# Front and end of a retention and ternary FFN layer rewritten: fewer zero products, w1 from one product per tile, the last batch reordered

### What does this kernel compute?

```python
def _bitlinear(x, w_latent):
    scale = clip(mean(abs(w_latent), axis=1), 1e-05)
    tern = clip(round(w_latent / scale), -1.0, 1.0)
    return x @ (tern * scale).T

xn = _layernorm(x)
o = _retention(xn @ Wq, xn @ Wk, xn @ Wv)      # o_i = sum over j <= i of gamma^(i-j) (q_i k_j) v_j, by head
h = _bitlinear(xn, w_fc) + gate * (xn @ v.T @ fast_b.T @ u.T)
r = maximum(h, 0.0)
out = x + o @ Wo + _bitlinear(r * r, w_proj)
```

### What does the change do?

`keep_warm` becomes `zero_products(n, wide)`: before the first real product stand 12 of 32 x 32 with one column and 3 of 128 x 128 with 512 columns, and none stand between the rank product and the first transposes. The ternary matrix of w1 is made unscaled by two operations (`fc_below` on GpSimd, `fc_tern` on VectorE); ScalarE scales the identity by each tile's scales (`fc_diag`), and one product per tile gives the scaled transpose; the first k projection comes behind it. Wo's scaling on VectorE comes ahead of the first `low_xn(after)`. The last batch leaves the common body: its scores come after half of the second products of the batch before, its output product is one fp32 product with the unsplit Wo, in two halves of 256 tokens in two PSUM banks, and each half is finished and stored by itself.

```diff
@@ GpSimd
+            nc.gpsimd.tensor_scalar(neg_half[:, 0:NF], sums[:, 0:NF], -0.5 / D, -0.5 * MIN_SCALE, ALU.mult, ALU.min)
+            nc.gpsimd.tensor_scalar(half_scale[:, 0:NF], sums[:, 0:NF], 0.5 / D, 0.5 * MIN_SCALE, ALU.mult, ALU.max)
...
-                ins = nc.gpsimd.tensor_scalar(fc_below[:, t, :], fc_in[:, t, :], neg_half[:, t:t + 1],
-                                              neg_scale[:, t:t + 1], ALU.is_lt, ALU.mult)
-            ins.then_inc(fc_below_ready, 1)
+                nc.gpsimd.tensor_scalar(fc_below[:, t, :], fc_in[:, t, :], neg_half[:, t:t + 1], None,
+                                        ALU.is_lt).then_inc(fc_below_ready, 1)
...
             over_batches(pool, body)
+            for f in range(NF - 1):
+                low_square(last, f)
@@ ScalarE
+            def scale_ident(t):
+                nc.scalar.activation(fc_diag[:, t, :], ident, ACT.Copy,
+                                     scale=scale[:, t:t + 1]).then_inc(fc_diag_ready, 1)
+
+            act.wait_ge(consts_in, 16)
+            act.wait_ge(fc_step, 2)
+            scale_ident(0)
+            scale_ident(1)
             round_xn(first)
+            scale_ident(2)
+            scale_ident(3)
             act.wait_ge(q_ready, 1)
-            nc.scalar.activation(q_pair[0][:, 1, :], q_dec[0][:], ACT.Copy,
-                                 scale=pair_rows[:, 1:2]).then_inc(q_spread, 1)
-            copy_k(first)
+            for s in range(PAIR):
+                nc.scalar.activation(q_pair[0][:, s, :], q_dec[0][:], ACT.Copy,
+                                     scale=pair_rows[:, s:s + 1]).then_inc(q_spread, 1)
             act.wait_ge(w1_done, 1)
             nc.scalar.activation(w1_hi[:], ps_y[:], ACT.Copy).then_inc(w1_rounded, 1)
+            copy_k(first)
+            root(first.step(1))
             copy_k_tok(first, 0)
-            root(first.step(1))
             copy_k_tok(first, 1)
...
             act.wait_ge(wo_turned, 1)
+            nc.scalar.activation(wo_full[:], ps_y[:, 0:D], ACT.Copy)
             nc.scalar.activation(wo_hi[:], ps_y[:, 0:D], ACT.Copy).then_inc(wo_rounded, 1)
+            high_square(first, 2)
             copy_k(first.step(1))
-            high_square(first, 2)
...
             over_batches(act, body)
-            high_o(last)
+            take_relu(last, 0)
+            take_square(last, 0)
+            high_o(last.step(-1))
+            high_square(last, 0)
+            for f in range(1, NF):
+                take_relu(last, f)
+                take_square(last, f)
+                high_square(last, f)
+            act.wait_ge(o_done, last.count(1, 1))
+            nc.scalar.activation(by_block(o_last)[:, :, 0], o_bank[:, :, 0], ACT.Copy).then_inc(o_last_ready, 1)
+            act.wait_ge(y_free, last.count(1, 3))
+            act.dma_start(out_feat[:, last_cols[1]], resid[:, last_cols[1]]).then_inc(out_stored, 16)
@@ VectorE
+            def ternary(t):
+                dve.wait_ge(fc_below_ready, t + 1)
+                nc.vector.scalar_tensor_tensor(out=fc_tern[:, t, :], in0=fc_in[:, t, :], scalar=half_scale[:, t:t + 1],
+                                               in1=fc_below[:, t, :], op0=ALU.is_gt,
+                                               op1=ALU.subtract).then_inc(fc_tern_ready, 1)
+
+            ternary(0)
             low_xn(first)
-            ternary_above(2)
-            ternary_above(3).then_inc(fc_above_ready, 1)
+            ternary(1)
             dve.wait_ge(q_table_in, 16)
             decay_q(first)
...
+            ternary(2)
+            ternary(3)
...
                 mask_scores(first, g)
-            low_xn(after)
             dve.wait_ge(proj_step, 1)
             nc.vector.reciprocal(inv_scale2[:], scale[:, NF:]).then_inc(inverse_ready, 1)
             dve.wait_ge(inverse_ready, 1)
             nc.vector.tensor_scalar(wo_scaled[:], wo_in, inv_scale2[:], None, ALU.mult).then_inc(wo_ready, 1)
+            low_xn(after)
...
+            before = last.step(-1)
+            take_states(before)
+            for k in range(3):
+                add_states(before, k)
+            low_o(before)
+            for g in range(NG):
+                mask_scores(last, g)
+            finish(before, ps_y)
             take_states(last)
             for k in range(3):
                 add_states(last, k)
-            low_o(last)
-            finish(last, ps_turn)
+
+            dve.wait_ge(hi_ready, last.count(NF, NF))
+            nc.vector.tensor_tensor(sq_lo[last.parity][:, NF - 1, :], square[last.parity][:, NF - 1, :],
+                                    sq_hi[last.parity][:, NF - 1, :].bitcast(F32),
+                                    ALU.subtract).then_inc(last_low_ready, 1)
+            dve.wait_ge(o_done, last.count(1, 1))
+            nc.vector.tensor_copy(by_block(o_last)[:, :, 1], o_bank[:, :, 1]).then_inc(o_last_ready, 1)
+            finish_half(0)
+            finish_half(1)
@@ TensorE
+            def last_second(f):
+                ready = (last_low_ready, 1) if f == NF - 1 else (lo_ready, last.count(NF, f + 1))
+                pe.wait_ge(*ready)
+                for sq in (sq_hi, sq_lo):
+                    for h in range(2):
+                        mm(last_banks[h][:, 0:HALF], w2[:, f, :], sq[last.parity][:, f, h * HALF:(h + 1) * HALF],
+                           start=(f == 0 and sq is sq_hi), stop=False)
...
-            keep_warm(3)
+            zero_products(12, False)
+            zero_products(3, True)
             pe.wait_ge(rank_loaded, 16)
             mm(ps_y[0:RANK, 0:D], fb_in, v_in, start=True, stop=True).then_inc(fbv_done, 1)
-            keep_warm(5)
             pe.wait_ge(consts_in, 16)
             turn_xn(first)
             pe.wait_ge(wqvk_split, 1)
             project_q(first)
-            project_k(first)
             pe.wait_ge(fbv_gated, 1)
             mm(ps_y[:], fbv[:], u_in, start=True, stop=True)
-            pe.wait_ge(fc_above_ready, 1)
-            pe.wait_ge(fc_below_ready, 1)
             for t in range(NF):
-                mm(ps_y[:, t * P:(t + 1) * P], fc_above[:, t, :], ident, start=False, stop=False, skip_group_check=True)
-                ins = mm(ps_y[:, t * P:(t + 1) * P], fc_below[:, t, :], ident, start=False, stop=True,
+                pe.wait_ge(fc_tern_ready, t + 1)
+                pe.wait_ge(fc_diag_ready, t + 1)
+                ins = mm(ps_y[:, t * P:(t + 1) * P], fc_tern[:, t, :], fc_diag[:, t, :], start=False, stop=True,
                          skip_group_check=True)
             ins.then_inc(w1_done, 1)
+            project_k(first)
...
+            before = last.step(-1)
+            pe.wait_ge(v_ready, last.count(2, 2))
+            hidden(last, 0)
+            carry(before)
+            hidden(last, 1)
+            pe.wait_ge(y_free, before.count(1, 1))
+            second_product(before, ps_y, range(0, 2))
+            pe.wait_ge(o_lo_ready, before.count(1, 1))
+            score(last)
+            second_product(before, ps_y, range(2, NF))
+            output_product(before, ps_y)
+            hidden(last, 2)
+            for _ in range(6):
+
+                mm(ps_turn[0:GW, 0:1], ident[0:GW, 0:GW], ident[0:GW, 0:1], start=True, stop=True)
+            gather_states(last)
+            hidden(last, 3)
+            pe.wait_ge(relu_ready, last.count(NF, 3))
+            last_second(0)
+            last_second(1)
+            own_values(last)
+            carry(last)
+            last_second(2)
+            last_second(3)
+            pe.wait_ge(o_last_ready, 2)
+            for h in range(2):
+                mm(last_banks[h][:, 0:HALF], wo_full[:], o_last[:, h * HALF:(h + 1) * HALF],
+                   start=False, stop=True).then_inc(y_done, 1)
```

More of the change, by code:

```diff
@@ L83, in over_batches @@
     with engine.Fori(0, NB // 2 - 1) as half:
-        body(Batch(half, 1), True)
-        body(Batch(half, 2), True)
-    body(Batch(NB // 2 - 1, 1), False)
+        body(Batch(half, 1))
+        body(Batch(half, 2))
 def build(nc, x_tok, x_feat, qvk_weights, ffn_weights, rank_weights, const, q_decay, out_feat):
@@ L113, in build @@
         proj_in, wo_in = po_in[:, 0:FF], po_in[:, FF:]
-        fc_above = sb("fc_above", [P, NF, D])
         fc_below = sb("fc_below", [P, NF, D])
+        fc_tern = sb("fc_tern", [P, NF, D])
+        fc_diag = sb("fc_diag", [P, NF, P])
         w1_hi = sb("w1_hi", [P, FF], F32R)
@@ L122, in build @@
         wo_scaled = sb("wo_scaled", [P, D])
+        wo_full = sb("wo_full", [P, D])
         wo_hi = sb("wo_hi", [P, D], F32R)
@@ L135, in build @@
         neg_half = sb("neg_half", [P, NF + 1])
-        neg_scale = sb("neg_scale", [P, NF])
         inv_scale2 = sb("inv_scale2", [P, 1])
@@ L163, in build @@
         o_lo = sb("o_lo", [P, SEQ], F32R)
+        o_last = sb("o_last", [P, SEQ])
         square = [sb(f"square{p}", [P, NF, SEQ]) for p in range(2)]
@@ L179, in build @@
         zeroed, wqvk_rounded, wqvk_split = sem("zeroed"), sem("wqvk_rounded"), sem("wqvk_split")
```

(112 more changed lines are left out.)

### What did one profiled run look like?

How to read it: one execution, slowest core, us unless ns; L and a number is a source line. 1 busy time by engine, 2 the same in 40 slices (tenths; PEclk the granted TensorE clock), 3 DMA queues, 4 the chain that set the end, 5 groups by cost and what they waited for, 6 DMA issues and landing times.

```text
span 133.0 us, 6491 instructions
## 1 busy us (share of the span) xinstructions
PE 121.4 (91%) x2833; PEld 92.8 (70%) x2833; DVE 95.9 (72%) x260; ACT 76.3 (57%) x152; POOL 66.1 (50%) x62
## 2 busy tenths in 40 slices
PE   4998999977999999999999999999999999997650
PEld 2333497865768878877788788877887888774430
DVE  0770969647979896989698969896989698349222
ACT  3221334966876388728873887288738872793010
POOL 7199800179452916390639163916391639257000
PEclk9999999999999999999999999999999999999996
DMA  4968700200000040013000400140010001000202
GB/s 109 305 181 330 310 0 5 84 0 2 5 0 5 31 139 0 5 44 119 0 0 25 132 0 0 41 116 0 0 46 33 0 0 65 14 5 5 79 5 79
DMA packets 3213, 7.71 MB, mean 58 GB/s; under 512 B 368, under 2 KB 624, under 8 KB 3072
## 3 DMA queue, kind: packets, MB, share of 16 engines
q1 hardware_dynamic: 2880, 7.14, 16.0%
q10 hardware_dynamic: 320, 0.37, 0.9%
HBM read 5.42 MB, written 2.10 MB: 56 GB/s over the span
## 4 chain that ended last, share of the span: by engine, by line
PE 81%; DVE 9%; ACT 4%; issue 3%; POOL 1%; DVEq 0%; POOLq 0%
PE ps_work L614 10%; PE ps_work L618 8%; PE ps_score L722 7%; PE ps_work L615 7%; PE ps_score L685 7%; PE ps_score L658 7%; PE ps_score L697 5%; PE ps_y L712 4%; PE ps_y L711 4%; PE ps_score L673 3%; PE ps_turn L623 2%; PE ps_y L715 2%; DVE scores L485 2%; DVE xn L460 2%; PE ps_turn L645 1%
## 5 line engine op out<-in xcount | busy, mean ns | idle before, releaser
L292 POOL TENSOR_TENSOR sq_lo<-square,sq_hi 128x512 fp32r<-128x512 f32 x32 | 41.0, 1295 | 37.8 <-ACT sq_hi L347 37.8
L338 ACT ACTIVATE square<-ps_work 128x512 f32<-128x512 f32 x32 | 19.1, 598 | 19.8 <-PE ps_work L618 19.0
L485 DVE TENSOR_TENSOR scores<-ps_score,cst 128x512 f32<-128x512 f32 x32 | 20.3, 681 | 1.4 <-PE ps_score L658 1.4
L297 POOL TENSOR_TENSOR q_pair<-q_dec,cst 128x1024 f32<-128x1024 f32 x7 | 13.3, 1895 | 14.8 <-DVE q_dec L470 14.8
L347 ACT ACTIVATE sq_hi<-square 128x512 fp32r<-128x512 f32 x32 | 19.9, 625 | 0.0
L343 ACT ACTIVATE square<-square 128x512 f32<-128x512 f32 x32 | 18.5, 629 | 0.0
L614 PE MATMUL ps_work<-xn_hi,w_hi 128*128 128x512 f32 x32 | 14.3, 446 | 1.4 <-DVE v_pad L476 0.9
L460 DVE TENSOR_SCALAR xn<-x_in,mean_var,rstd 128x128 f32<-128x128 f32 x32 | 15.0, 531 | 0.3
L466 DVE TENSOR_TENSOR xn_lo<-ps_turn,xn_hi 128x512 fp32r<-128x512 f32 x8 | 5.5, 692 | 11.4 <-ACT xn_hi L325 11.4
L685 PE MATMUL ps_score<-scores,v_pad 64*32 64x64 f32 x1024 | 12.0, 227 | 1.2 <-issue 1.2
L618 PE MATMUL ps_work<-xn_lo,w_hi 128*128 128x512 f32 x32 | 12.7, 397 | 0.0
(11 more groups left out here) (109 smaller groups left out, 241.9 us busy)
## 6 DMA issues: line engine op xcount, KB each, us to landing
x_in<-x_tok SPq DMA_DIRECT2D x8, 256.0 KB, 3.3
resid<-x_feat SPq DMA_DIRECT2D x1, 2048.0 KB, 7.9
out_feat<-resid SPq DMA_DIRECT2D x8, 256.0 KB, 2.2
po_in<-ffn_weights SPq DMA_DIRECT2D x1, 320.0 KB, 3.1
fc_in<-ffn_weights SPq DMA_DIRECT2D x1, 256.0 KB, 3.7
q_table<-q_decay SPq DMA_DIRECT2D x1, 256.0 KB, 3.4
wqvk<-qvk_weights ACTq DMA_DIRECT2D x1, 192.0 KB, 3.8
cst<-const ACTq DMA_DIRECT2D x1, 129.0 KB, 3.9
```

The source lines that it names most:

```text
L292: nc.gpsimd.tensor_tensor(sq_lo[p][:, f, :], square[p][:, f, :], sq_hi[p][:, f, :].bitcast(F32), ALU.subtract).then_inc(lo_ready, 1)
L338: nc.scalar.activation(square[b.parity][:, f, :], ps_work[f % 2][:], ACT.Relu).then_inc(relu_ready, 1)
L485: nc.vector.tensor_tensor(scores[:, g].rearrange("p t s i -> p (t s) i"), ps_score[:, g].rearrange("p (a i) -> p a i", i=BLK), causal.unsq ...
```

### What were the times without the change?

| | |
|---|---|
| time, median of 3 runs | 135.22 us (135.04 to 136.95) |
| profiled execution | 135.19 us, span 133.0 us |
| mean granted TensorE clock | 0.991 |
| PE matmul busy | 121.4 us (91%) |
| PE weight load busy | 92.8 us (70%) |
| DVE busy | 95.9 us (72%) |
| ACT busy | 76.3 us (57%) |
| POOL busy | 66.1 us (50%) |
| zero products, L722 | 16 records, 10.0 us busy |

### What did the forecast say?

It took TensorE's program order to bound the front, and a chain through four engines the end. Front 5.4 us less, end 2.2 us less: 135.2 - 5.4 - 2.2 = 127.6 us, range 125.4 to 130.8.

### Did it help?

The edit saved 5.5% of the run time.

| | before | after |
|---|---|---|
| median | 135.13 us (134.05 to 136.95, 4 runs) | 128.37 us (127.35 to 131.13, 4 runs) |
| ratio | | 0.945, 95% interval 0.9346 to 0.9554 |
| profiled execution, span | 135.19 us, 133.0 us | 127.37 us, 125.3 us |
| PE matmul busy | 121.4 us | 116.7 us |
| zero products, records | 16 wide | 24 tiny, 6 wide |

Faster, by 7.7 us of span between the two profiled executions.

The account below looks back on a forecast made before the run.

Parts of the forecast that it names:

- The dropped zero products: Front, before the transposes: dropping the second block of zero products starts them at 8.3 instead of 12.08 us, saving 3.8 us.
- One product per tile of w1: Front, between transposes and rounding of w1: one product per tile instead of two removes four of eight, estimated 0.9 us.
- the k projection moved behind w1: Front: the three k products, moved behind w1, come back before the scores, so they count nothing.
- Wo's scaling earlier: Front: Wo's scaling, moved ahead of the low part of x, releases its transpose about 0.7 us earlier.
- passed on whole to the loop: Front to loop: the 5.4 us saved in front reach the loop whole, its body being unchanged.
- The end: Last batch: earlier scores and a shorter chain after the last carry, less some time given back; stated as 2.2 us less.
- earlier scores: End: with the carry and only half of the second products ahead, the last scores start 1.2 us earlier than 117.81.
- the chain behind the last carry: End, last carry to last update's start: two half copies side by side and fp32 halves need about 1.3 us, not 2.38.
- given back: End: half of the last batch's second products stay behind the carry and cost some 0.3 us again.
- The rival, a slow TensorE through the front: Front: TensorE keeps the first zero products' pace, roughly 5 us of products take 10, time 132.6 us; no separate chance given.

### Why was the prediction right?

The time, 128.37 us (127.36 where the granted clock was full throughout), against a forecast of 127.6 and a range of 125.4 to 130.8, was right, and so was the side. Its terms:

- **The dropped zero products, the main cause.** The prediction put the transposes at 8.3 us instead of 12.08 and took 3.8 us for it. They started at 8.44, 3.64 earlier. Taking those five products alone out of the old kernel moved its trace by 3.87 us, up to the last batch, and the profiled execution from 135.19 to 131.79 us; putting them back in the new one moved the front by 4.84 us and raised the time from 127.36 to 132.0 in its shortest executions. This block is half of the 7.7 us of span between the profiled executions. The times are less clear than the traces: over ten executions the old kernel without the five had a median of 135.43 us, 2.4 less than the old kernel in the same session, at lower granted clocks.
- **One product per tile of w1.** 0.9 was forecast. From the first of these products to the rounding of w1 lay 18.36 - 16.27 = 2.09 us, now 13.18 - 11.98 = 1.20: 0.89. The lead at the rounding, 5.18 us, is larger than the 4.5 at the scores because the k projection moved behind w1 and takes its 0.65 back there, as forecast. An experiment with eight products again fell in a stretch at half of the full clock (0.51), so that this term rests on the two traces alone.
- **Wo's scaling earlier.** 0.7 was forecast; the lead grew by 0.79 between the first states and the first carry, and with the old order put back 0.80 was lost. TensorE's wait for the scaled Wo, 0.7 us before, is gone. The mechanism was only half of the one named: the low part of x in front of the scaling takes 0.69, but the scaling itself also shrank, from 1.12 us beside a GpSimd subtraction to 0.29 ahead of it.
- **The lead of the front "passed on whole to the loop".** Right: the lead of 5.33 us at the first carry is 5.68 at the last batch. The further 0.35, some 0.06 a batch, is also there when the old end is put behind the new front, and not in the old kernel without the five zero products; but the new front without any wide zero products has lost it again. Its cause wasn't looked for.
- **The end, where the sum came out and a step was wrong.** The forecast's terms, 1.2 for earlier scores, 1.1 for the chain behind the last carry and 0.3 given back, add up to 2.0 and not to the 2.2 that it states; 2.0 was measured, but from other parts. The last scores were put 1.2 us earlier, since less work stands ahead of them: measured 0.68. What was gained by moving products behind them was mostly lost again, because the carry of the batch before, now earlier in TensorE's program, waits 1.59 us for VectorE's prefix sums, which it did not in the kernel before; the forecast priced no such wait. And all of the 0.68 was given back before the last carry, 0.23 between scores and states (six tiny products stand there) and 0.48 between states and carry, where a hidden tile now lies. So that step was worth nothing. In its place a hole of 1.16 us in TensorE's last own values disappeared, in which it had waited for nothing that the profile names, and which the prediction had not priced: that was luck. The copies and fp32 halves behind the last carry brought 0.83 (3.43 us from the carry's start to the first update, now 2.60), close to the 0.8 forecast for them after the 0.3; from the copy on, where the forecast counted 2.38 us, it is 1.55 now against its 1.3 and 0.3. With the old end put back, the span grew by 2.7 us, 1.85 of which were a hole at the same place.
- **The rival, a slow TensorE through the front.** It did not come in the profiled execution, but its mechanism is real: with the last three wide zero products also gone, TensorE, idle for 3.9 us before the first transposes, ran 512-column products at 0.63 us instead of 0.39, and the first scores came 3.9 us later. The block that was dropped stood behind products that had already brought the faster pace; the one that was kept brings it. It does not secure it in every execution: in the one of the changed kernel with w1's eight products and Wo's old order, the granted clock was 0.51 between 12.5 and 16.0 us, and the first scores came 3.1 us later.

### What carries over to other kernels?

Filler products are worth what they bring up to the moment when the first real operands are ready; look in the timeline when those are ready, since the fillers behind that point were plain delay here. In a loop bound by one engine's program order, such a delay of the front reached the last batch undiminished (3.87 us at the first scores, 3.86 at the last), so a front is worth as much attention as a body. Price an end by the starts of the same work in both traces, step by step, and ask of work that is moved forward whether its operands are ready there: a sum can come out right from a step that brought nothing and a hole whose closing nobody priced.

### What did the hardware show unexpectedly?

- Holes of 0.9 to 2.0 us in TensorE's straight stretches of program, which fit a place in the program. One moved by exactly ten products when ten product records were removed some 110 us earlier, kept its place and its 1.16 us when the store beside it was held back, and ended 2.4 us after the start of a 16 KB packet on the instruction queue. All four traces with the old end have it in the last own values (1.16, 1.16, 1.54 and 1.85 us); of four with the new end one has it (0.89 us, with six wide zero records fewer). So whether the new order closes it or only the place of the packet is not shown, and that part of the gain (1.16 us) can go with an edit of TensorE's program. The Trainium skill ("Runtime: NRT & Kernel Launch", Instruction fetch mechanics) says that instructions are refilled in blocks of 16 KiB and that crossing a boundary is mostly hidden; the packets agree with the size, while here a crossing that fits these holes cost about a microsecond.
- A VectorE scaling of 128x128 fp32 took 1.12 us while GpSimd subtracted two fp32 tiles, and 0.29 without. The Trainium skill ("GPSIMD Engine Reference", 1. Specifications) says that the two engines share SBUF interfaces, with contention for VectorE instructions in a 2-port mode or with two SBUF inputs; the two durations agree with such a contention, though no run here shows the mode of the scaling.
